# Attention with the softmax sums of eight tiles in steps of their own, a ring of twelve tiles and side bursts every four steps

## The edit

- The sums are taken for eight tiles at once (16 matmuls, `GROUP = 8`), in a step that has no burst and no value tile of its own; `value_order` lays out both. The ring has twelve tiles in place of eight, and an exponential checks the ring every eighth step, against the sums and against the value tiles.
- `BURSTS` are steps 3, 7, 11, ... 63; before, the first six were three steps apart and the others four. There are 16 in a unit as before.
- The f32 matmul over the squares is gone. VectorE turns the squares by 32x32 blocks, reduces them, and the inverse root is taken over 128x16 elements; ScalarE's Ln and Exp stand in two steps, 14 and 17, and VectorE spreads the result with one more transpose.
- The copy that doubled the inverted sums (`spread`) is gone; the sums are added into all four groups of partitions at once.

```diff
@@ -21,10 +21,12 @@
 NU = 32
 US = 2 * NT
 NTL = NU * US
-RING = 8
+RING = 12
+GROUP = 8
 XB = 8
-BURSTS = (0, 3, 6, 9, 12, 15, 23, 27, 31, 35, 39, 43, 47, 51, 55, 59)
-SS_STEP, NORM_STEP = 18, 20
+BURSTS = tuple(range(3, US, 4))
+NORM_STEP = 26
+ROOT_STEPS = (14, 17)
 
 
 class Count:
@@ -151,20 +153,24 @@
 
 def value_order():
 
-    order, k = [], 0
+    values, sums, k, g = [], [], 0, 0
     for i in range(NTL + US):
         u, ls = i // US, i % US
         slot, half = burst_of(ls)
         busy = u < NU and slot is not None and part_of(side_of(u, slot), half)[0]
-        due = []
-        if not (busy or (u >= 1 and ls == SS_STEP)):
+        due, group = [], None
+        if not busy and g < NTL // GROUP and i >= GROUP * g + GROUP + 1:
+            group = g
+            g += 1
+        elif not busy:
             while k < NTL and k <= i - 2 and len(due) < 2:
                 if k % NT == 0 and k > 0 and i < k + 4:
                     break
                 due.append(k)
                 k += 1
-        order.append(due)
-    return order
+        values.append(due)
+        sums.append(group)
+    return values, sums
 
 
 def use_numbers():
...
@@ -364,13 +365,17 @@
     Qb = [[sb(st, f"Qb{i}_{m}", [128, 512], BF16) for m in range(2)] for i in range(3)]
     xs = sb(st, "xs", [128, 512], F32)
     asum = sb(st, "asum", [128, 512], F32)
-    zc = sb(st, "zc", [128, 512], F32)
     zt = sb(st, "zt", [128, 512], F32)
-    zr = sb(st, "zr", [64, 16], F32)
-    zq = sb(st, "zq", [128, 16], F32)
-    zrep = sb(st, "zrep", [128, 512], F32)
+    zp = sb(st, "zp", [128, 16], F32)
+    zr = sb(st, "zr", [128, 16], F32)
+    zm = sb(st, "zm", [128, 16], F32)
+    zl = sb(st, "zl", [128, 16], F32)
+    zi = sb(st, "zi", [128, 16], F32)
+    zrep = zt
+    hbs = ExitStack()
+    hb = [sb(hbs, f"hb{i}", [128, D], BF16) for i in range(2)]
+    hbs.close()
     t1 = [sb(st, f"t1_{i}", [128, 512], F32) for i in range(2)]
-    ubuf = sb(st, "ubuf", [128, 512], F32)
     anbuf = [sb(st, f"anbuf{i}", [128, 512], BF16) for i in range(2)]
 
     pts = ExitStack()
...
@@ -672,24 +676,21 @@
                                    skip_group_check=True)
             mm.then_inc(s_satt, 1)
 
-        def sum_tiles(k):
+        def sum_tiles(g):
+            k = GROUP * g
             n, j = k // NT, k % NT
-            if j == 3 and n >= 1:
+            if j == 0 and n >= 1:
                 te.wait_ge(s_zf, n)
-            for q in range(4):
-                p0 = (k - 3 + q) % RING * 1024
+            te.wait_ge(s_se, k + GROUP)
+            for q in range(GROUP):
+                p0 = (k + q) % RING * 1024
                 for hd in range(2):
                     c0 = 64 * (q % 2) + 32 * hd
                     mm = te.matmul(psZ[c0:c0 + 32, :], ones32[:, :],
                                    pt[:, p0 + hd * 512:p0 + hd * 512 + 512],
-                                   start=(j == 3 and q < 2), stop=(j == NT - 1 and q >= 2),
+                                   start=(j == 0 and q < 2), stop=(j == NT - GROUP and q >= GROUP - 2),
                                    tile_position=(0, c0), skip_group_check=True)
             mm.then_inc(s_zb, 1)
-
-        def sum_squares(u):
-            bank = open_use(("ss", u))
-            te.wait_ge(s_csq, u + 1)
-            te.matmul(bank[:, :], onesblk[:, :], xs[:, :], start=True, stop=True).then_inc(s_pu, 1)
 
         def out_proj(label, lo, hi):
             _, c, t, h = label
@@ -756,12 +757,10 @@
             u, ls = i // US, i % US
             if i < NTL:
                 score_tile(i)
+            if SUMS[i] is not None:
+                sum_tiles(SUMS[i])
             for k in VALUES[i]:
                 value_tile(k)
-                if k % 4 == 3:
-                    sum_tiles(k)
-            if u >= 1 and ls == SS_STEP:
-                sum_squares(u - 1)
             if u < NU and ls == NORM_STEP and norm_of(u):
                 norms(norm_of(u)[0], norm_of(u)[1])
             slot, half = burst_of(ls)
...
@@ -895,23 +894,22 @@
             ve.wait_ge(s_satt, (n + 1) * NT)
             step(ve.tensor_copy(xs[:, :], psX[:, :]))
             ve.tensor_tensor(asum[:, :], xs[:, :], psY[:, :], op=ALU.add).then_inc(s_xy, 1)
-            ve.wait_ge(s_zb, (n + 1) * NT // 4)
+            ve.wait_ge(s_zb, (n + 1) * NT // GROUP)
             ve.transpose(zt[:, :], psZ[:, :]).then_inc(s_zf, 1)
             ve.wait_ge(s_zf, n + 1)
 
         def invert():
 
             zt3 = zt.rearrange("p (b r) -> p b r", r=32)
-            step(ve.tensor_tensor(zr[0:64, :], zt3[0:64, :, 0], zt3[64:128, :, 0], op=ALU.add))
-            step(ve.reciprocal(zr[0:64, :], zr[0:64, :]))
-
-        def spread():
-            for part in range(4):
-                h0 = 32 * (part // 2)
-                i = ve.tensor_copy(zq[32 * part:32 * part + 32, :], zr[h0:h0 + 32, :])
-            step(i)
+            for g in range(4):
+                h0 = 32 * (g // 2)
+                step(ve.tensor_tensor(zr[32 * g:32 * g + 32, :], zt3[h0:h0 + 32, :, 0],
+                                      zt3[h0 + 64:h0 + 96, :, 0], op=ALU.add))
+            step(ve.reciprocal(zr[:, :], zr[:, :]))
+
+        def spread(small):
             step(ve.transpose(zrep.rearrange("p (b r) -> p b r", r=32)[:, :, :],
-                              zq[:, :].unsqueeze(2).to_broadcast([128, 16, 32])))
+                              small[:, :].unsqueeze(2).to_broadcast([128, 16, 32])))
 
         def first_map(u):
             ve.wait_ge(s_xy, 2 * u + 1)
@@ -919,25 +917,30 @@
 
         def second_map(u):
             ve.wait_ge(s_xy, 2 * u + 2)
-            step(ve.tensor_tensor(zc[:, :], asum[:, :], zrep[:, :], op=ALU.mult))
-            step(ve.scalar_tensor_tensor(t1[u % 2][:, :], zc[:, :], lamneg[:, 0:1], t1[u % 2][:, :],
+            step(ve.tensor_tensor(xs[:, :], asum[:, :], zrep[:, :], op=ALU.mult))
+            step(ve.scalar_tensor_tensor(t1[u % 2][:, :], xs[:, :], lamneg[:, 0:1], t1[u % 2][:, :],
                                          op0=ALU.mult, op1=ALU.add))
-            ve.tensor_tensor(xs[:, :], t1[u % 2][:, :], t1[u % 2][:, :], op=ALU.mult
-                             ).then_inc(s_csq, 1)
-
-        def mean_square(u):
-            ve.wait_ge(s_pu, USE[("ss", u)] + 1)
-            ve.tensor_scalar(ubuf[:, :], bank_of(("ss", u))[:, :], 1.0 / 64, float(EPS),
-                             op0=ALU.mult, op1=ALU.add).then_inc(s_cu, 1)
-            ve.wait_ge(s_cu, u + 1)
-            ve.nop().then_inc(s_pe, 1)
+
+        def turn_squares(u):
+            step(ve.tensor_tensor(xs[:, :], t1[u % 2][:, :], t1[u % 2][:, :], op=ALU.mult))
+            step(ve.transpose(zt[:, :], xs[:, :]))
+
+        def mean_square():
+            step(ve.reduce_sum(zp[:, :], zt.rearrange("p (b r) -> p b r", r=32)[:, :, :], axis=AX.X))
+            for g in range(4):
+                h0 = 64 * (g // 2)
+                step(ve.tensor_tensor(zm[32 * g:32 * g + 32, :], zp[h0:h0 + 32, :],
+                                      zp[h0 + 32:h0 + 64, :], op=ALU.add))
+            ve.tensor_scalar(zm[:, :], zm[:, :], 1.0 / 64, float(EPS), op0=ALU.mult, op1=ALU.add
...
+                             ).then_inc(s_cu, 1)
 
         def finish_unit(u):
             ve.wait_ge(s_cr, u + 1)
+            spread(zi)
             if u >= 2:
                 p, qc = unit(u - 2)
                 ve.wait_ge(s_ast[qc][u % 2], chunk_stored(qc, u % 2, u - 2))
-            ve.scalar_tensor_tensor(anbuf[u % 2][:, :], t1[u % 2][:, :], gg[:, 0:1], ubuf[:, :],
+            ve.scalar_tensor_tensor(anbuf[u % 2][:, :], t1[u % 2][:, :], gg[:, 0:1], zrep[:, :],
                                     op0=ALU.mult, op1=ALU.mult).then_inc(s_can, 1)
 
         def add_residual(label):
@@ -1067,20 +1070,22 @@
             if (ls == 4 and u >= 1) or (ls == 38 and u < NU):
                 invert()
             if (ls == 5 and u >= 1) or (ls == 39 and u < NU):
-                spread()
+                spread(zr)
             if ls == 6 and u >= 1:
                 second_map(u - 1)
+            if ls == 7 and u >= 1:
+                turn_squares(u - 1)
+            if ls == 8 and u >= 1:
+                mean_square()
             if ls == 40 and u < NU:
                 first_map(u)
-            if ls == SS_STEP and u >= 1:
-                mean_square(u - 1)
             if u < NU and ls == NORM_STEP and norm_of(u):
                 largest(norm_of(u)[0], norm_of(u)[1])
                 if norm_of(u)[1] == 2:
                     shift_product()
-            if ls == 27 and u >= 1:
+            if ls == 22 and u >= 1:
                 finish_unit(u - 1)
-            if ls == 28 and u < NU and norm_of(u) and norm_of(u)[1] == 2:
+            if ls == 31 and u < NU and norm_of(u) and norm_of(u)[1] == 2:
                 shift_row(norm_of(u)[0])
 
         for s in range(34):
@@ -1133,11 +1138,13 @@
             sc.wait_ge(s_ml, q + 1)
```

(34 more changed lines are left out.)

## The program it belongs to

```python
# x: (4, 4096, 1024); 16 heads of 64, each with two score maps of width 32
h = layernorm(x)
q, k = rope(h @ Wq) * 32**-0.5, rope(h @ Wk)       # (b, 32 maps, s, 32)
v = h @ Wv                                         # (b, 16 heads, s, 64)
probs = softmax(einsum('bhqd,bhkd->bhqk', q, k))   # over 4096 keys
w = probs[map 1] - lam * probs[map 2]              # per head
attn = einsum('bhqk,bhkd->bhqd', w, v)
attn = attn * rsqrt(mean(attn**2, -1) + 1e-5) * subln_g * (1 - LAMBDA_INIT)
x = x + attn @ Wo
t = layernorm(x)
p = softmax(t @ gate_w); top2 of 8
out = x + silu(t @ w0.T + b0) * p0 * [0 is first] + silu(t @ w1.T + b1) * p1 * [1 is second]
```

## Where the time went without the edit

| | |
|---|---|
| time, median | 2420.05 us |
| lowest | 2418.67 us |
| profiled execution: time, span | 2419.32 us, 2417.8 us |
| TensorE busy (matmul) | 2065.1 us (85%) |
| ScalarE busy | 2105.6 us (87%) |
| VectorE busy | 799.2 us (33%) |
| GpSimd busy | 455.4 us (19%) |
| chain of waits, largest shares | exponentials (L1176) 34%, scores (L652) 16% |

### One profiled run, no edit

The page is one execution under the profiler, slowest core; times in us unless marked ns, Lnnn a source line. Parts: engine busy times, 40 slices in busy tenths (PEclk is TensorE's granted clock), DMA queues, the critical chain, the costliest instruction groups (busy, mean ns, idle before and its releaser), DMA issues.

```text
span 2417.8 us, 63354 instructions; the slowest of 8 cores (2408.7 to 2417.8 us)
## 1 busy us (share of the span) xinstructions
PE 2065.1 (85%) x23792; PEld 828.9 (34%) x23792; DVE 799.2 (33%) x1628; ACT 2105.6 (87%) x2312; POOL 455.4 (19%) x515
## 2 busy tenths in 40 slices
PE   4759999999999999999777798987999879998757
PEld 2433334433334333344322233322333223432224
DVE  5732333233332233332211133233333323332334
ACT  5539999999999999999999999999989999999911
POOL 5844342124431134411000000000000000000000
PEclk9879999999999999999999999999999999999977
DMA  9550112021111101122811321113201222110110
GB/s 241 160 108 21 35 41 41 21 56 30 45 32 44 47 17 44 43 58 59 165 41 41 93 41 41 39 32 99 53 29 41 58 68 72 41 41 12 38 55 35
DMA packets 59136, 137.71 MB, mean 57 GB/s; under 512 B 12976, under 2 KB 34000, under 8 KB 52704
## 3 DMA queue, kind: packets, MB, share of 16 engines
q1 hardware_dynamic: 31280, 86.40, 14.0%
q0 software_dynamic: 27568, 47.27, 8.1%
HBM read 112.61 MB, written 33.59 MB: 60 GB/s over the span
## 4 chain that ended last, share of the span: by engine, by line
PE 44%; ACT 36%; issue 12%; POOL 2%; DVE 2%; DMA 2%; SPq 1%; ACTq 1%; DVEq 0%; POOLq 0%
ACT pt L1176 34%; PE psS L652 16%; PE psX L668 5%; PE psP L594 5%; PE psZ L683 4%; PE psP L736 4%; PE psP L586 3%; PE psP L701 2%; PE psP L692 1%; PE psP L724 1%; DMA xb<-x 1%; PE pn L736 1%; ACT zb L1156 1%; ACT ubuf L1138 1%; DMA wk_s<-wk 1%
## 5 line engine op out<-in xcount | busy, mean ns | idle before, releaser
L1176 ACT ACTIVATE pt<-psS 128x1024 bf16<-128x1024 f32 x2048 | 1939.2, 1027 | 135.3 <-PE psS L652 123.3
L652 PE MATMUL psS<-Qb,Kb 64*64 64x512 bf16 x8192 | 839.1, 398 | 253.0 <-ACT pt L1176 226.2
L668 PE MATMUL psX<-pt,Vb 64*64 64x512 bf16 x4096 | 717.1, 381 | 1.1 <-ACT pt L1176 0.8
L668 PE MATMUL psY<-pt,Vb 64*64 64x512 bf16 x4096 | 707.1, 382 | 0.0
L652 PEld LDWEIGHTS psS<-Qb,Kb 64*64 64x64 bf16 x8192 | 263.8, 104 | 960.5 <-issue 930.1
L683 PE MATMUL psZ<-pt,ones_s 128*32 128x512 bf16 x4096 | 318.4, 388 | 0.0
L668 PEld LDWEIGHTS psX<-pt,Vb 64*64 64x64 bf16 x4096 | 247.1, 106 | 84.6 <-issue 25.9
L668 PEld LDWEIGHTS psY<-pt,Vb 64*64 64x64 bf16 x4096 | 223.6, 106 | 0.0
L1259 POOL DMA_DIRECT2D attn_s<-anbuf x32 | 17.9, 559 | 873.0 <-DVE anbuf L940 800.7
L896 DVE COPY xs<-psX 128x512 f32<-128x512 f32 x64 | 44.2, 691 | 366.0 <-PE psY L668 365.9
L1215 POOL TENSOR_TENSOR Est<-tec,tos 128x512 bf16<-128x512 f32 x48 | 63.3, 1319 | 362.1 <-DVE toc L832 361.0
(11 more groups left out here) (169 smaller groups left out, 1715.5 us busy)
## 6 DMA issues: line engine op xcount, KB each, us to landing
Kb<-K_s SPq DMA_DIRECT2D x192, 128.0 KB, 4.2
Vb<-V_s SPq DMA_DIRECT2D x24, 1024.0 KB, 5.2
xb<-x SPq DMA_DIRECT2D x32, 512.0 KB, 5.8
V_s<-vst POOLq DMA_DIRECT2D x64, 128.0 KB, 2.3
x<-x SPq DMA_DIRECT2D x16, 512.0 KB, 7.6
out<-zb POOLq DMA_DIRECT2D x16, 512.0 KB, 3.7
K_s<-Est POOLq DMA_DIRECT2D x32, 128.0 KB, 2.2
K_s<-Ost POOLq DMA_DIRECT2D x32, 128.0 KB, 2.2
```

The lines of the kernel that those rows point to most:

```text
L652: mm = te.matmul(psS[kh * 64:kh * 64 + 64, p * 1024 + hd * 512:p * 1024 + hd * 512 + 512], Kb[ks % 3][r:r + 64, k0:k0 + 64], Qb[u % 3][m][ ...
L668: mm = te.matmul(bank[hd * 64:hd * 64 + 64, :], Vb[vs % 2][r:r + 64, j * 128 + hd * 64:j * 128 + hd * 64 + 64], pt[r:r + 64, p0 + hd * 512 ...
L1176: sc.activation(pt[:, r * 1024:r * 1024 + 1024], psS[:, p * 1024:p * 1024 + 1024], AF.Exp, scale=SCALE).then_inc(s_se, 1)
```

## A guess before measuring

The prediction took ScalarE and TensorE to share the limit. ScalarE's own time (-27), f32 matmul waits (-10), even bursts (-14) and sums of eight (+19) gave -32 us, about 2390 us, range 2340 to 2430.

## On the chip

Run time stayed within half a per cent, down by 0.24%.

The changed kernel takes 2413.54 us (median) against 2419.22 us of the kernel before in the same set of runs: 0.9976 of the time, 95% interval 0.9964 to 0.9987. That is 5.7 us faster, and about a fifth of the 30 us that were forecast. The profiled execution has a span of 2411.5 us.

The account below looks back on a forecast made before the run.

Parts of the forecast that it names:

- VectorE's longer chain ends just before step 14 needs it: On VectorE, the lengthened chain was to finish just before step 14 of a unit; no cost was entered in the sum.
- ScalarE saves 0.85 us a unit: On ScalarE, two wide activations (1.26 us a unit) become two of 0.2 us each; 27 us saved over 32 units.
- the f32 matmul and the dense bursts cost waits that go: On TensorE, dropping the f32 matmul saves 10 us of waiting; even bursts save 14 us over units with side work.
- the third of a microsecond that was counted for it: Waiting expected to go with the f32 matmul, perhaps a third of a microsecond per unit, 10 us in all.
- ScalarE's 0.21 us of idle time: In units with side work, ScalarE was said to lose 0.21 us once in four steps because the next scores come late.
- Sums of eight tiles in one step give 0.05 to 0.1 us back at each step: At 256 steps with sums, time was expected to be lost again, 13 to 25 us in all; +19 in the sum.
- The strongest way to the other side: Each step of sums costs ScalarE a burst's full 0.21 us, in quiet units too: 54 us, giving about 2447 us.
- the forecast sum: Whole kernel: -27 - 10 - 14 + 19 = -32 us, giving about 2390 us.
- 1.2 us from the busy time of the sums before: On TensorE, the 16 matmuls for sums of eight tiles, at 0.077 us each, were to take 1.2 us in one step.

## Looking back

### Why the prediction was wrong, though its sum held elsewhere

The forecast was 2390 us, 30 us faster; measured were 2413.5 us, 5.7 us faster.

**The main cause.** The last burst of a unit moved from step 59 to step 63. What it produces in the units with key or query projections is rotated and squared by GpSimd, and this work now falls on the moment at which VectorE divides by the softmax sums, at the head of the next unit. Four small VectorE operations (32x16 elements) took 4.30 us beside GpSimd's three squares and 1.03 us without them. VectorE takes the next burst out of psP, the PSUM bank of the bursts, only behind that division. So TensorE found psP occupied and stood idle for 2.33 us in the unit shown, and ScalarE's exponentials waited 2.75 us; at four of the nine such waits TensorE also ran at a granted clock of 0.50, in the unit shown for about three microseconds. Nine units were 68.2 us long in place of 65.6 before, 24 us in all, while every other group of units gained. With GpSimd's squares held back until VectorE was through, and nothing else altered, the kernel took 2386.8 us and those units 65.3 us; with VectorE's take of the burst put ahead of the division it took 2384.4 us.

**"VectorE's longer chain ends just before step 14 needs it."** This is the step that failed. The prediction asked when the chain is due at ScalarE, which takes the root at step 14. It did not ask what else stands behind the chain on VectorE, an engine that works in order: the taking over of the burst of step 7, without which TensorE can't begin the burst of step 11. Nor did it ask who runs beside VectorE once the last burst is moved by four steps. Both could be read in the profile of before, here at the head of a unit behind such a rotation, first GpSimd's last square and then the division's first add:

```profile
701.45 1.15 POOL L1232 TENSOR_TENSOR sqA<-sqe,sqo 128x512 bf16<-128x512 bf16 x1
```

```profile
702.36 0.28 DVE L905 TENSOR_TENSOR zr<-zt 64x16 f32<-64x16 f32 x1
```

The square ended at 702.6 us, and the add, 0.18 us long where GpSimd is quiet, waited for that end. So the two touched by a hair only, and the change moves the squares by four steps of about 0.95 us.

**A second, smaller loss in the same units.** The change also moves the step of the norms from 20 to 26. In it TensorE adds up the squares of the keys or queries into psP, and VectorE takes their largest (`red`). It now stands right ahead of the burst of step 27, which waits for psP, and ScalarE waits behind it:

```profile
732.65 1.03 PE L590 MATMUL psP<-wv_s,hT 128*128 128x256 bf16 x8 [0.72 <-DVE red L845]
```

```profile
734.25 1.94 ACT L1184 ACTIVATE pt<-psS 128x1024 bf16<-128x1024 f32 x2 [1.18 <-PE psS L656]
```

Only the nine units have this step. There the exponential behind step 27 starts 2.20 us after the one before it, and 1.16 us after it in the other five units with projections: about 1 us a unit, 9 us in all. It stays with the squares held, where the nine units are 65.3 us long and the other five 64.0. The prediction did not name it, and no run moved this step alone.

**ScalarE saves 0.85 us a unit, the f32 matmul and the dense bursts cost waits that go.** This held in its direction. The two root steps take 0.22 us each where they took 0.63. The f32 matmul had cost more than the third of a microsecond that was counted for it: in units without side work the exponential behind step 18 started 1.40 us after the one before it, and now 0.92 us. The five units with projections whose head has no rotation went from 65.5 to 63.9 us, the units from 19 on from 69.4 to 68.1. The loss at a burst was read too low: ScalarE's 0.21 us of idle time was counted, but the exponentials overlap a little at their ends, and from 743.70 to 747.68 us four of them took 3.98 us where four starts 0.914 us apart take 3.66; so a burst cost 0.32 us.

**Sums of eight tiles in one step give 0.05 to 0.1 us back at each step.** They cost more. In units without side work every step of sums makes the next exponential start late, here from one such step to the next:

```profile
1275.32 7.44 ACT L1184 ACTIVATE pt<-psS 128x1024 bf16<-128x1024 f32 x8
1282.91 15.18 ACT L1184 ACTIVATE pt<-psS 128x1024 bf16<-128x1024 f32 x16
```

Eight exponentials took 7.59 us from start to start, where eight at 0.91 us take 7.3. Over the four units without side work the exponential behind a step of sums starts 1.22 us after the one before it; before, the sums of four, twice as often, mostly made it 0.98. As an estimate from these starts, 0.31 us less twice 0.07, the sums of eight give back some 0.17 us a step. In units with projections the start comes 1.05 us after the one before it, from unit 19 on 1.18. The strongest way to the other side had named a cost of 0.21 us at each such step, in quiet units too. The new steps did cost that and more in quiet units (0.31 us) and from unit 19 on (0.27), and 0.14 us in units with projections. Its total of 2447 us did not come, since the sums of four that go had cost something as well. A unit without side work went from 61.8 to 61.3 us.

**The sum.** With the collision taken away the kernel is 31 to 33 us below the kernel before (2386.8 and 2384.4 against 2417.7 us), and the forecast sum was 32 us. That they agree so closely is partly luck: the f32 matmul and the bursts had cost more than was counted, the sums cost more too, and the norms' 9 us are in the measured time and not in the sum.

**The parts can't be priced one by one.** The new burst steps alone, with the step of the norms, made the kernel before 1.6% slower (2458.8 us). The rest of the change with the old burst steps took 2466 us. There the longer chain on VectorE stands ahead of a take that TensorE needs three steps later, and TensorE waits for it, 2.06 us in a unit without any rotation; such units were 68.2 us long. Together the parts are 0.24% faster. That the chain alone was the cause in the changed kernel is ruled out by the run with the squares held, which has the same chain in the same order.

The Trainium skill, page "SBUF — State Buffer", section "SBUF: two separate sides", says that VectorE and GpSimd share a pair of ports to SBUF as an exclusive lock: of a GpSimd operation that reads SBUF and a VectorE operation with two inputs in SBUF, the one that starts first keeps the pair to its end, and the other waits. The same section counts a copy of f32 from SBUF to SBUF on VectorE among the operations that need the pair. The traces agree on who can be held up: adds and copies alike were stretched (1.03 to 4.30 us and 0.70 to 3.84 us for four), a copy out of PSUM beside GpSimd's last square was not (0.69 us), and an add was not while GpSimd only issued stores (0.18 us). On who goes first they do not: the third of the four adds began at 707.12 us and the first square at 707.48 us by their records, yet the add came through only behind the second square. GpSimd's recorded times are rough, so how the two engines take turns stays open. It is the order of the engines and not the lock alone that made it cost time: in the middle of a unit the same adds were stretched to 4.31 us, and the exponential behind step 43 started only 0.35 us later for it.

### What to carry to other kernels

When work is moved in an engine that works in order, list everything that stands behind it on that engine and who waits for each, not only the consumer of the work itself; here the costly one was the release of a PSUM bank. When a producer's step is moved, follow its output to the last engine that handles it and see what else that engine shares at that time. To see such a loss, compare the lengths of the units in groups: here a mean change of 0.24% hid a loss of 24 us in nine units and a gain in every other group. And ask what else such a group has in common: the nine units with the collision are also the nine with the step of the norms, and a part of their loss is that step's.

### What the runs showed of the hardware

Four VectorE adds on 32x16 elements, 1.02 to 1.03 us together where GpSimd was quiet, took 4.30 us beside three GpSimd operations of 1.05 to 1.15 us. Two of the four came through before the squares; the third and the fourth took

```profile
707.12 2.46 DVE L906 TENSOR_TENSOR zr<-zt 32x16 f32<-32x16 f32 x1
709.68 1.18 DVE L906 TENSOR_TENSOR zr<-zt 32x16 f32<-32x16 f32 x1
```

where such an add takes 0.18 us alone: the third waited over two squares that followed each other, the fourth over the last. The squares kept their length beside the adds; beside a VectorE multiplication over 128x512 elements one of them took 1.43 us in place of 1.15 (unit 2, at 309.29 us).

An idle stretch of TensorE of 2.33 us, in a kernel that otherwise ran at full clock there, was followed by about three microseconds at a granted clock of 0.50, in which four score matmuls took 0.64 us and not 0.39 to 0.41. It is not so each time: of the nine waits for psP, 1.55 to 3.45 us long, four brought a stretch at the lower clock with them, and three of 3.16 to 3.19 us did not. What decides it these runs do not show.

And 16 column-tiled matmuls of 128x32 by 512 columns took 1.05 us, as long as a burst of eight of 256 columns; the prediction had taken 1.2 us from the busy time of the sums before.
